# Loading the experts' products batch by batch from two queues, with the limits read ahead

## The edit

A load of a group (two batches) becomes two loads of one batch each, one requested by SyncE and one by ScalarE, and the additions of a group wait for both. Both engines first read all 24 limits into registers, then go through the groups. The order of the waits changes, and the stores are divided between the two engines.

```diff
-        def load_product(eng, g):
-            eng.dma_start(prod_sb[:, fin(g), :, :], ...).then_inc(y_in[g], 16)
+        def load_products(eng, k):
+            eng.wait_ge(limit_step, 12)
+            bounds = []
+            for g in range(NF):
+                bounds.append((eng.value_load(limit[0:1, g, 0:1], min_val=16, max_val=16 * 4),
+                               eng.value_load(limit[0:1, g, 1:2], min_val=16, max_val=16 * 4),
+                               eng.value_load(limit[0:1, g, 2:3], min_val=16, max_val=16 * 3)))
+            for g in range(NF):
+                low, high, last = bounds[g]
+                for j in bufs[BUFS // 2:BUFS - 1]:
+                    eng.wait_ge(y_out[j], high)
+                eng.wait_ge(y_out[BUFS - 1], last)
+                for j in bufs[:BUFS // 2]:
+                    eng.wait_ge(y_out[j], low)
+                b = g * FIN + k
+                eng.dma_start(prod_sb[:, b, :, :],
+                              results[b * N * TOP_K:(b + 1) * N * TOP_K, :].rearrange(
+                                  "(n k) d -> n k d", k=TOP_K)).then_inc(y_in[g], 16)
+
+        def store_sums(eng, first):
+            for g in range(first, NF, 2):
+                eng.wait_ge(sum_ready, g + 1)
+                eng.dma_start(out_v[:, fin(g), :], x1[:, fin(g), :]).then_inc(out_done, 16)
...
         @block.sync
...
-            sp.wait_ge(limit_step, 12)
-            for g in range(NF):
-                low = sp.value_load(limit[0:1, g, 0:1], min_val=16, max_val=16 * 4)
-                high = sp.value_load(limit[0:1, g, 1:2], min_val=16, max_val=16 * 4)
-                last = sp.value_load(limit[0:1, g, 2:3], min_val=16, max_val=16 * 3)
-                for j in bufs:
-                    sp.wait_ge(y_out[j], low if j < BUFS // 2 else high if j < BUFS - 1 else last)
-                load_product(sp, g)
+            load_products(sp, 0)
+            store_sums(sp, 0)
...
         @block.scalar
...
             for s in range(7, TILES + LAG2):
                 tile_step(s)
-            for g in range(NF):
-                act.wait_ge(sum_ready, g + 1)
-                act.dma_start(out_v[:, fin(g), :], x1[:, fin(g), :]).then_inc(out_done, 16)
+            load_products(act, 1)
+            store_sums(act, 1)
...
         @block.vector
...
-                dve.wait_ge(y_in[g], 16)
+                dve.wait_ge(y_in[g], 16 * FIN)
```

More of the change, by code:

```diff
@@ L411, in fin @@
             return slice(g * FIN, (g + 1) * FIN)
-        def load_product(eng, g):
-            eng.dma_start(prod_sb[:, fin(g), :, :],
-                          results[g * FIN * N * TOP_K:(g + 1) * FIN * N * TOP_K, :].rearrange(
-                              "(b n k) d -> n b k d", b=FIN, k=TOP_K)).then_inc(y_in[g], 16)
+        def load_products(eng, k):
[20 more added lines that the diff above has]
+                eng.dma_start(out_v[:, fin(g), :], x1[:, fin(g), :]).then_inc(out_done, 16)
         block = ctx.enter_context(nc.Block())
```

## The computation

```python
x = x + xattn(layernorm(x), ctx, Wq, Wk, Wv, Wo, bo)          # x: 16 x 128 x 128, 8 heads of 64
h = layernorm(x)
raw_gate = softmax(einsum('btd,de->bte', h, gate))            # 16 experts
_, topk_idx = top_k(raw_gate, 3)
gate_topk = raw_gate, zero outside topk_idx, divided by its sum
hidden = relu(einsum('btd,edh->bteh', h, W1) + b1)            # hidden of 256
expert_out = einsum('bteh,ehd->bted', hidden, W2) + b2
x = x + einsum('bte,bted->btd', gate_topk, expert_out)
```

## Where the time went without the edit

| what | value |
|---|---|
| time, median of 3 runs | 241.53 us (241.24 to 243.12) |
| the profiled execution: its own time | 241.7 us |
| the profiled execution: its span | 240.0 us |
| PE, DVE, ACT, POOL busy | 87%, 74%, 67%, 58% of the span |
| `prod_sb<-results`, SyncE's queue | 8 loads of 384.0 KB, median 3.4 us to landing |
| `out<-x`, ScalarE's queue | 8 stores of 128.0 KB, median 2.1 us to landing |

### One profiled run, no edit

One profiled execution on the slowest core, in us unless ns is written; L12 is line 12 of the kernel. 1 busy time (PEld: TensorE's weight loads), 2 busy tenths in 40 slices (PEclk: granted clock), 3 DMA queues, 4 the chain that ended last, 5 costly groups with the idle time before them and its releaser, 6 DMA issues.

```text
span 240.0 us, 6189 instructions
## 1 busy us (share of the span) xinstructions
PE 208.1 (87%) x1778; PEld 178.1 (74%) x1778; DVE 177.7 (74%) x700; ACT 161.6 (67%) x608; POOL 139.9 (58%) x184
## 2 busy tenths in 40 slices
PE   7979899999999999999995778999999999996000
PEld 7758778888888888888874666889899999985000
DVE  3378999988889888898999778665555555556930
ACT  5398679898898988989877355566666666664000
POOL 5401342455665557655566777777777777777730
PEclk9999999999999999999999999999999999999555
DMA  6920997123311223140114611556656451143770
GB/s 208 244 87 13 318 344 175 36 77 92 91 49 53 80 89 90 46 143 25 35 36 103 143 49 45 222 145 160 162 146 171 134 168 65 55 119 115 214 223 22
DMA packets 31712, 28.74 MB, mean 120 GB/s; under 512 B 4176, under 2 KB 29136, under 8 KB 31296
## 3 DMA queue, kind: packets, MB, share of 16 engines
q1 hardware_dynamic: 23584, 17.58, 27.1%
q0 software_dynamic: 3696, 8.40, 9.9%
q10 hardware_dynamic: 4400, 2.38, 3.6%
HBM read 17.90 MB, written 10.44 MB: 118 GB/s over the span
## 4 chain that ended last, share of the span: by engine, by line
PE 64%; DVE 13%; DMA 5%; ACT 5%; POOL 5%; issue 4%; SPq 1%; POOLq 1%; DVEq 0%
PE s_ps L1217 5%; PE q_ps L1180 5%; PE s_ps L1265 5%; PE o_ps L1245 5%; PE k_ps L1180 5%; PE q_ps L1272 5%; PE o_ps L1265 5%; PE k_ps L1272 4%; PE v_ps L1195 4%; PE oT_ps L1228 4%; ACT prob L637 4%; POOL results L582 2%; DVE smax L767 2%; PE oT_ps L1281 2%; PE v_ps L1281 2%
## 5 line engine op out<-in xcount | busy, mean ns | idle before, releaser
L541 POOL DMA_INDIRECT lists<-xrow,slot x48 | 54.6, 1137 | 39.8 <-DVE xrow L795 26.6
L582 POOL DMA_INDIRECT results<-yg,xt x63 | 60.5, 960 | 19.2 <-issue 11.9
L637 ACT ACTIVATE prob<-s_ps,nmax 128x128 f32<-128x128 f32 x128 | 45.3, 371 | 12.8 <-DVE nmax L771 12.8
L651 ACT ACTIVATE yg<-y_sb,xt 128x128 f32<-128x128 f32 x63 | 25.3, 402 | 28.9 <-DVE y_sb L829 28.9
L767 DVE TENSOR_REDUCE smax<-s_ps 128x4 f32<-128x512 f32 x32 | 22.0, 687 | 7.8 <-PE s_ps L1217 7.8
L637 ACT ACTIVATION_READ_ACCUMULATOR prob<-s_ps,nmax 128x1 f32 x128 | 26.8, 209 | 0.0
L1265 PE MATMUL s_ps<-w_sb,hidT 128*128 x144 | 22.6, 280 | 0.8 <-DVE y_sb L829 0.5
L1042 DVE TENSOR_TENSOR prob<-prob,rsum 128x512 f32<-128x512 f32 x32 | 22.1, 692 | 1.1
L1265 PEld LDWEIGHTS s_ps<-w_sb,hidT 128*128 128x128 f32 x144 | 19.0, 192 | 1.9 <-issue 1.6
L557 POOL TENSOR_TENSOR rstd<-ve,neg_half 128x1 f32<-128x1 f32 x16 | 9.6, 598 | 17.8 <-DVE ve L949 17.6
L1272 PE MATMUL q_ps<-w_sb,xtT 128*128 x64 | 19.2, 382 | 0.0
(11 more groups left out here) (192 smaller groups left out, 523.7 us busy)
## 6 DMA issues: line engine op xcount, KB each, us to landing
w_sb<-in_L_ffn_W SPq DMA_DIRECT2D x32, 128.0 KB, 2.5
xt<-lists SPq DMA_DIRECT2D x63, 65.0 KB, 2.1
prod_sb<-results SPq DMA_DIRECT2D x8, 384.0 KB, 3.4
b_sb<-in_L_ffn_b SPq DMA_DIRECT2D x1, 2048.0 KB, 9.5
b_sb<-in_L_ffn_b SPq DMA_DIRECT2D x1, 1024.0 KB, 14.1
out<-x ACTq DMA_DIRECT2D x8, 128.0 KB, 2.1
results<-yg,xt POOLq DMA_INDIRECT x63, 2.4
lists<-filling ACTq DMA_DIRECT2D x1, 975.0 KB, 11.4
```

The source lines that it names most:

```text
L541: pool.indirect_dma_start(lists, bass.IndirectOffsetOnAxis(ap=slot[b % 2][:, k:k + 1], axis=0), xrow[b % ROWS][:, k, :], None).then_inc(li ...
L582: pool.indirect_dma_start(results, bass.IndirectOffsetOnAxis(ap=xt[s][:, DEST:DEST + 1].bitcast(I32), axis=0), yg[j][:, :], None).then_inc ...
L637: last = nc.scalar.activation(prob[p][:, g, c, :], s_ps[g][:, c, :], ACT.Exp, bias=nmax[p][:, g, c:c + 1], scale=SCALE, accum_out=psum_row ...
L651: nc.scalar.activation(yg[k % BUFS][:, :], y_sb[k % 2][:, :], ACT.Copy, scale=xt[k][:, GATE:GATE + 1]).then_inc(yg_ready, 1)
```

## Measured

Change in run time: +4.4%.

| | before | after |
|---|---|---|
| time, median | 242.15 us (4 runs, 241.24 to 243.12) | 252.85 us (4 runs, 251.46 to 253.77) |
| the profiled execution: time, span | 241.7, 240.0 us | 251.46, 249.4 us |
| SyncE through with the last store | 236.5 us | 249.0 us |
| GpSimd's closing DRAIN ends | 239.75 us | 239.49 us |

The ratio of after to before is 1.0436, with a 95% interval of 1.0366 to 1.0507: slower. The profiled execution after is the shortest of its four; the other three spans are 250.4 to 251.7 us at a lower mean granted clock (0.931 to 0.935 against 0.945), so the spans of the two profiled executions differ by 9.4 us where the medians differ by 10.7.

The account below looks back on a forecast made before the run. Bound by ScalarE's reads behind its last tile: reads end 235.5, waits and request 236.4, landing 239, additions 249.7, plus 5.5 store and closing gives span 255.2, plus 1.5 is 256.7; predicted 256.5 us, 8 in 10 between 250 and 261.

Parts of the forecast that it names:

- The price of the reads: ScalarE's 24 register reads behind its last tile: 0.57 to 0.64 us each, 13.7 to 15.4 us together, ending about 235.5.
- The course of the additions: VectorE after the first landing: additions start at 239 and run VectorE-bound, 1.34 us a group, 10.7 us, to 249.7.
- an estimated 2.6: Landing of the first half load: about 2.6 us, estimated, as the load of twice the size took 3.88.
- The 0.9 us: ScalarE between its reads and first load: 16 waits and a request take 0.9 us, as on SyncE, giving 236.4.
- storing and closing take the remaining 5.5 us of the span: End of the kernel, after the last additions: 5.5 us before the change, added again after 249.7 for span 255.2.
- the end is set by SyncE's program: Late loads before the change: SyncE's program, not transfers, sets the end; three reads fill most of a 2.9 us gap.
- The rival that was weighed: ScalarE's reads take next to no time; additions run unbroken from 220.42 to 231.1, 238.1 us; faster by over 1%: 0.05.

## Review

### Why the time came out within the range, and which step missed

**The main cause.** The change puts 24 register reads into ScalarE's program behind its last tile, and every group's additions wait for a load that ScalarE requests behind them. They took 13.3 us (220.6 to 233.95), and with them alone left out the kernel took 242.0 us, ratio to before 0.9996 (0.9959 to 1.0033), instead of 252.85. With each group's three reads moved between the requests it took 249.99 us. Splitting the loads over two engines cost nothing in the time: with ScalarE's reads left out the stores were in at 237.3 us, against 236.5 before the change, still ahead of 239.96, when GpSimd was through.

**The price of the reads held.** The forecast took 0.57 to 0.64 us for one, from SyncE's gaps before the change; ScalarE took 0.55, so its 24 reads took 13.3 us where the sum had 14.6. A TENSOR_LOAD row alone is only 0.28 us; the rest is the register arithmetic and the check behind it (0.15 us and 0.02) and gaps. The Trainium skill, page "DMA: Bandwidth & Descriptors", section "Latency and other measured facts", gives about 600 ns as the floor of a `tensor_load`; here the TENSOR_LOAD row, at 0.28 us, lies below that, and a whole checked read, at 0.55 us, only comes near it; the measured price is the one that counts.

**The course of the additions held in kind.** They began at 236.93 where 239 was forecast, because ScalarE's reads ended 1.5 us sooner than summed (233.95 against 235.5), the stretch from them to the request took 0.67 us instead of 0.9, and the first half load landed in 2.21 us instead of an estimated 2.6. The 0.9 us was also a slip in the sum: it ran to the end of SyncE's request (229.63), while a landing is counted from the request's start (229.27), so the 0.36 us of the request stood in the sum twice. As forecast they ran without a break, in 10.1 us instead of 10.7: three additions take 1.34 us by themselves, but 1.26 where groups follow each other; 18 in 7.60 us, in the profile before, already said so.

**The step that missed** is the term "storing and closing take the remaining 5.5 us of the span", and with it "the end is set by SyncE's program". Storing and closing took 2.4 us after the change (247.04 to 249.4). Before it, the last store was in at 236.5 us, and the program waited until 239.75 for GpSimd's DRAIN, the instruction with which that engine closes its program; so GpSimd set the end, and not SyncE. So the first 3.1 us by which the change delayed the stores cost nothing, and the forecast counted them: 3.1 of the 5.8 us by which the predicted span of 255.2 was too long. The additions' early start makes up 2.1 of the others, and their shorter course 0.6. The time of 252.85 was inside the range of 250 to 261, 3.65 below the forecast of 256.5. That it lay no further off is in part luck: the profiled execution, with the span of 249.4, took 251.46 us, and the other three took 1.0 to 2.3 us more at a lower mean granted TensorE clock, for which the forecast had no term.

**The rival that was weighed would not have come true either.** It said that with the reads out of the way the time would fall to 238.1 us. With ScalarE's reads left out it was 242.0, and with SyncE's reads ahead and nothing else changed 241.92, though the last additions ended 1.5 us sooner: GpSimd's DRAIN ended at 239.96 and 239.55. Only with GpSimd's last seven scatters, which carry spare rows only, left out as well did it fall, to 237.46 us, with the DRAIN through at 233.4 and the stores at 236.8. So the gain that reading ahead on SyncE was worth could not show in this kernel as it stood.

The chain of waits had hidden this. It was followed from the last recorded work, an addition that ended at 234.5, in a span of 240.0, and the 5.5 us behind it were taken for one thing. The closing rows of each engine, which say who came last, had not been read.

What stays open: the change with GpSimd's seven scatters left out as well was not run, nor a kernel in which ScalarE reads the limits ahead of its last tiles instead of behind them. The four timed executions of the change also differ among themselves by 2.3 us, with TensorE's mean granted clock between 0.931 and 0.945; what sets that clock was not examined.

### What to carry to other kernels

A checked register read took 0.55 to 0.64 us in these kernels, on SyncE and on ScalarE, so moving reads off one engine's path helps only if no other engine gets them onto its own: before giving an engine a share of the requests, write down what its program has to do between its last work and the first request. Before counting a gain or a loss at the end of a kernel, find which engine closes last; here 3.1 us of delay were free, and 1.5 us of gain were worth nothing, because GpSimd ended at 239.55 to 239.75 us either way. A stretch between the last work and the end of the span should be split into its parts before it enters a sum.

### What the runs showed that was not expected

GpSimd's closing DRAIN ends long after its last scatter. In the kernel before, that scatter starts at 229.54, SyncE had seen the last one land by 233.5, and the DRAIN ends at 239.75, 10.2 us after the start. The same distance was 10.2 us after the change, 10.35 with ScalarE's reads left out, 10.2 with ScalarE's reads between its requests, 10.15 with SyncE's reads first, and 9.6 with seven scatters fewer (223.84 to 233.43). What GpSimd does in the last 6 us was not examined.

Of three loads of 384 KB requested within 1.8 us, with SyncE's reads first, the last landed after 6.65 us, against 3.88 when the last two requests stood 2.9 us apart. Two thirds of what the earlier request had won (2.8 of 4.3 us) went there. That the loads delay each other is not shown to be all of it, for the stores and GpSimd's scatters run in the same stretch: with the last seven scatters left out and the requests just as close, the last load landed after 5.1 us.
